# A vision tower on one core: the down projection of the second FFN by row tile, and new orders for all engines

**Profiler page.** How to read it: one execution, slowest core, us unless ns; L and a number is a source line. 1 busy time by engine, 2 the same in 40 slices (tenths; PEclk the granted TensorE clock), 3 DMA queues, 4 the chain that set the end, 5 groups by cost and what they waited for, 6 DMA issues and landing times.

```text
span 331.7 us, 9823 instructions
## 1 busy us (share of the span) xinstructions
PE 304.7 (92%) x3902; PEld 231.1 (70%) x3902; DVE 280.6 (85%) x786; ACT 188.9 (57%) x322; POOL 85.3 (26%) x134
## 2 busy tenths in 40 slices
PE   7999999998998988987999989999799997999845
PEld 6787888886776776666657668767476676588324
DVE  3353899999999999999799989989098998599993
ACT  5234931046859456694376863678459455664623
POOL 6221000451123155144331023622113413032000
PEclk9999999999999999999899999999799998999989
DMA  7997035000000000000000000100000000001101
GB/s 277 420 422 287 0 102 184 0 1 3 2 0 0 4 2 2 2 4 4 2 0 2 3 4 0 59 9 3 4 2 2 2 0 5 3 4 65 65 1 63
DMA packets 5612, 16.70 MB, mean 50 GB/s; under 512 B 528, under 2 KB 2752, under 8 KB 5056
## 3 DMA queue, kind: packets, MB, share of 16 engines
q1 hardware_dynamic: 5344, 15.80, 12.6%
q10 hardware_dynamic: 224, 0.29, 0.2%
HBM read 13.99 MB, written 2.10 MB: 48 GB/s over the span
## 4 chain that ended last, share of the span: by engine, by line
DVE 47%; PE 40%; issue 8%; ACT 2%; POOL 1%; DMA 1%; DVEq 0%; SPq 0%; ACTq 0%; POOLq 0%
DVE o L965 17%; PE banks L616 8%; PE banks L624 7%; PE banks L672 6%; DVE stats L860 5%; DVE z L871 4%; PE banks L816 4%; DVE h L856 4%; PE banks L748 3%; PE banks L720 2%; DVE qs L1056 2%; PE banks L826 2%; PE banks L789 2%; DVE gated L1051 2%; PE banks L835 1%
## 5 line engine op out<-in xcount | busy, mean ns | idle before, releaser
L965 DVE SCALAR_TENSOR_TENSOR o<-v,taps,o 128x64 f32<-128x64 f32 (+14 forms) x240 | 73.3, 379 | 0.0
L672 PE MATMUL banks<-wp_sb,xT 128*128 128x256 f32 x192 | 46.1, 397 | 0.8 <-DMA xT<-in_x 0.8
L412 POOL TENSOR_SCALAR ve<-mv 128x2 f32<-128x2 f32 x32 | 7.9, 246 | 134.6 <-DVE mv L863 134.6
L672 PEld LDWEIGHTS banks<-wp_sb,xT 128*128 128x128 f32 x192 | 37.4, 199 | 6.7 <-DMA xT<-in_x 1.5
L624 PE MATMUL banks<-zT,mixer_sb 128*128 128x256 f32 x128 | 30.8, 385 | 0.0
L624 PE MATMUL banks<-zT,attn_sb 128*128 128x256 f32 x128 | 30.4, 384 | 0.0
L421 POOL TENSOR_TENSOR h<-h,by_row_sb 128x512 f32<-128x512 f32 x16 | 20.4, 1276 | 36.6 <-DVE z L871 36.6
L871 DVE TENSOR_SCALAR z<-h,mv,rstd 128x256 f32<-128x256 f32 x64 | 24.7, 430 | 4.4 <-POOL rstd L415 4.2
L624 PEld LDWEIGHTS banks<-zT,attn_sb 128*128 128x128 f32 x128 | 23.6, 190 | 4.5 <-issue 1.0
L508 ACT ACTIVATE hid<-banks,by_part_sb 128x256 f32<-128x256 f32 x64 | 24.9, 485 | 2.5 <-PE banks L708 2.4
L624 PEld LDWEIGHTS banks<-zT,mixer_sb 128*128 128x128 f32 x128 | 23.5, 190 | 3.6 <-issue 0.4
(11 more groups left out here) (152 smaller groups left out, 626.3 us busy)
## 6 DMA issues: line engine op xcount, KB each, us to landing
xT<-in_x SPq DMA_DIRECT2D x7, 768.0 KB, 4.9
out<-h SPq DMA_DIRECT2D x8, 256.0 KB, 2.1
q_blocks<-in_w_gate_up SPq DMA_DIRECT2D x1, 1024.0 KB, 9.0
gated<-in_w_gate_up SPq DMA_DIRECT2D x1, 1024.0 KB, 10.9
attn_sb<-in_attn SPq DMA_DIRECT2D x1, 1024.0 KB, 8.6
att_blocks<-in_w_down SPq DMA_DIRECT2D x1, 1024.0 KB, 8.7
wp_sb<-in_w_patch SPq DMA_DIRECT2D x3, 256.0 KB, 4.4
xT<-in_x SPq DMA_DIRECT2D x3, 256.0 KB, 4.8
```

What stands on the lines that cost most here:

```text
L672: ins = pe.matmul(banks.at("patch", c)[:, t * HID:(t + 1) * HID], xT[c % XT_BUFS][:, k, tok(t)], wp_sb[:, k, :], start=(k == 0), stop=(k = ...
L965: link(vec.scalar_tensor_tensor(dst[:, :, lag:], src[:, :, 0:SEQ - lag], tap, dst[:, :, lag:], ALU.mult, ALU.add))
```

**Starting point.**

| | before |
|---|---|
| median of 3 runs | 334.02 us (333.84 to 334.17) |
| the profiled execution | 333.65 us, span 331.7 us |
| TensorE (PE) busy | 304.7 us, 92%, 3902 matmuls and as many weight loads |
| VectorE (DVE) busy | 280.6 us, 85%, 786 instructions |
| ScalarE (ACT) busy | 188.9 us, 57% |
| chain that ended last | DVE 47%, PE 40%, issue 8%, ACT 2% |

**Task.**

```python
def _act_quant(x):
    scale = 127.0 / jnp.clip(jnp.max(jnp.abs(x), axis=-1, keepdims=True), 1e-05)
    return jnp.clip(jnp.round(x * scale), -128.0, 127.0) / scale

def _bitlinear(x, w):
    return jnp.einsum('bsi,oi->bso', _act_quant(x), _weight_quant(w))

gate = jax.nn.silu(_bitlinear(x, w_gate))
up = _bitlinear(x, w_up)
return _bitlinear(gate * up, w_down)
...
h = h + _L1_ffn_ref(_layernorm(h, axis=-1), ...)
```

**Modification.** The maximum, the scales, the down projection, the last addition and the store are made by row tile: `qmax` becomes `qm0` and `qm1`, `fin` becomes `fin0` and `fin1`, `db` gets a bank of its own, and each chunk is stored in two halves. One small operation of the scales is fused into its neighbour. The lists of all engines are replaced by new ones, which were made with a count of TensorE's instructions in blocks of 256; only parts of three lists are shown.

```diff
@@ the orders, cut: a stretch and the end of TensorE's, and the ends of ScalarE's and VectorE's @@
...
-    k.5:5 sumsb.4 g3.2:67 u1.6:0 turn1.7:2 ffa.6:56 u1.7:3 spread.4:01 q.5:2 ffb.6:45 u2.6:7 av.3:23 scores.5:01
-    u2b.6 sumsa.5:6 proj.3:4 sumsb.5 av.4:23 ffa.7:01 proj.4:5 spread.5:23 ffb.7:67 turn3.3:4 u2.7:0 v2.6:1
+    u2.6:5 turn3.3:6 q.5:2 u2b.6 vv.5:0 v2.6:7 wo.7:3 g0.3:46 scores.5:12 g1.3:50 turn2.6:7 g2.3:34 turn1.7:6
+    g3.3:57 k.6:0 u1.7:3 q.6:1 ffa.7:45 vv.6:2 t4a.3:6 turn3.4:7 t4b.3:0 sumsa.5:3 ffb.7:12 u2.7:4 g0.4:57
...
-    da.5:6 db.4 db.5 turn3.6:7 g0.6:23 g1.6:50 g2.6:41 g3.6:76 turn3.7:2 g0.7:53 g1.7:40 g2.7:71 g3.7:26 t4a.6:5
-    da.6:4 t4b.6:7 t4a.7:3 t4b.7:1 db.6 da.7:2 db.7
+    turn3.6:1 proj.7:2 g0.6:30 g1.6:45 g2.6:61 g3.6:73 turn3.7:4 g0.7:62 g1.7:71 t4a.5:3 g2.7:40 t4b.5:5 g3.7:71
+    da.5:3 db.5:4 t4a.6:5 t4b.6:7 da.6:0 db.6:6 t4a.7:1 t4b.7:4 da.7:2 db.7:5
...
-    gqb.5 xqt.6 s0.6 s1.6 s2.6 s3.6 xqt.7 s0.7 s1.7 s2.7 s3.7 gqa.6 gqb.6 gqa.7 gqb.7
+    xqt.6 s0.6 s1.6 s2.6 s3.6 xqt.7 s1.7 gqa.5 s2.7 gqb.5 s3.7 s0.7 gqa.6 gqb.6 gqa.7 gqb.7
...
-    fin.2 qn0.5 addproj.6 qn1.5 fin.3 q3.6 addproj.7 fin.4 fin.5 q3.7 m0.6 m1.6 m2.6 m3.6 qmax.6 m0.7 m2.7 m1.7
-    m3.7 qn0.6 qmax.7 qn1.6 qn0.7 qn1.7 fin.6 fin.7
+    addproj.7 m2.6 qn1.5 m3.6 q3.7 qm1.6 m0.6 qn0.5 m1.6 qn1.6 m1.7 qm0.6 m2.7 qn0.6 m3.7 fin1.5 m0.7 qm1.7
+    qm0.7 fin1.6 qn0.7 qn1.7 fin0.5 fin0.6 fin0.7 fin1.7
...
         mad_done = sem("mad_done")
         att_lower = sem("att_lower")
         att_upper = sem("att_upper")
-        scale_ready = sem("scale_ready")
-        quantised = sem("quantised")
+        scale_ready = [sem(f"scale_ready{t}") for t in range(TT)]
+        down_scale = [sem(f"down_scale{t}") for t in range(TT)]
+        quantised = [sem(f"quantised{t}") for t in range(TT)]
         vec_chain = sem("vec_chain")
         out_landed = [sem(f"out_landed{i}") for i in range(H_BUFS)]
 
...
                     sp.dma_start(raw["down"], w_down).then_inc(down_landed, 16)
                 elif op == "lattn":
                     sp.dma_start(attn_sb[:, :, :], attn).then_inc(attn_landed, 16)
-                elif op == "store":
-                    sp.wait_ge(*banks.taken("da", c))
-                    sp.dma_start(out_ch[c, :, :, :], h[c % H_BUFS][:, :, :]).then_inc(out_landed[c % H_BUFS], 16)
+                elif op in ("store0", "store1"):
+                    t = int(op[-1])
+                    sp.wait_ge(*banks.taken(DOWN[t], c))
+                    sp.dma_start(out_ch[c, :, t, :], h[c % H_BUFS][:, t, :]).then_inc(out_landed[c % H_BUFS], 16)
             for i in range(H_BUFS):
-                sp.wait_ge(out_landed[i], 16 * len(range(i, NCHUNK, H_BUFS)))
+                sp.wait_ge(out_landed[i], 16 * TT * len(range(i, NCHUNK, H_BUFS)))
 
         @block.gpsimd
         def _(pool):
...
                 elif op in ("gqa", "gqb"):
                     t = 0 if op == "gqa" else 1
                     if c >= 2:
-                        act.wait_ge(*banks.full("da", c - 2))
+                        act.wait_ge(*banks.full(DOWN[t], c - 2))
                     bank_out(("t4a", "t4b")[t], c, flat2(gated_qT[b][:, t, :, :]), banks.at(("t4a", "t4b")[t], c).bitcast(F16),
                              ACT.Copy, bias=-HALF_ZERO)
 
...
                         ins.then_inc(banks.ready_of(op, c, k), 1)
                 elif op in ("t4a", "t4b"):
                     t = 0 if op == "t4a" else 1
-                    pe.wait_ge(quantised, TT * c + t + 1)
+                    pe.wait_ge(quantised[t], c + 1)
                     bank_free(op, c)
                     bank = banks.at(op, c).bitcast(F16)
                     low_half = gated[b][:, t, :].bitcast(F16).rearrange("p (c w) -> p c w", w=2)
...
                     t = 0 if op == "da" else 1
                     pe.wait_ge(tern_done, 3)
                     pe.wait_ge(*banks.taken(("t4a", "t4b")[t], c))
-                    if t == 0:
-                        bank_free(op, c)
+                    bank_free(op, c)
                     for k in range(FF):
-                        ins = pe.matmul(banks.at("da", c)[:, t * HID:(t + 1) * HID], gated_qT[b][:, t, k, :], wd_q[:, k, :],
+                        ins = pe.matmul(banks.at(op, c)[:, 0:HID], gated_qT[b][:, t, k, :], wd_q[:, k, :],
                                         start=(k == 0), stop=(k == FF - 1))
-                    if t == TT - 1:
-                        ins.then_inc(banks.ready_of("da", c), 1)
+                    ins.then_inc(banks.ready_of(op, c), 1)
 
         @block.vector
         def _(vec):
...
                 elif op == "embed":
                     vec.wait_ge(posb_ready, 1)
                     if c >= H_BUFS:
-                        vec.wait_ge(out_landed[g], 16 * (c // H_BUFS))
+                        vec.wait_ge(out_landed[g], 16 * TT * (c // H_BUFS))
                     add_rows("patch", c, 0, posb[:, None, :].to_broadcast([P, TT, HID]))
                 elif op == "addwo":
                     add_rows("wo", c, 1, h[g][:, :, :])
...
                     vec.wait_ge(*banks.taken(GATE[i], c, 0))
                     vec.wait_ge(*banks.full(GATE[i], c, 1))
                     vec.tensor_tensor(part, part, banks.at(GATE[i], c, 1), ALU.mult).then_inc(banks.out_of(GATE[i], c, 1), 1)
-                elif op == "qmax":
-                    u_scale, m, inv, q_scale, d_scale = (qs[c][:, i, :] for i in (3, 5, 6, 8, 9))
-                    for i in range(4):
+                elif op in ("qm0", "qm1"):
+                    t = int(op[-1])
+                    u_scale, m, inv, q_scale, d_scale = (qs[c][:, i, t:t + 1] for i in (3, 5, 6, 8, 9))
+                    for i in (2 * t, 2 * t + 1):
                         vec.wait_ge(*banks.taken(GATE[i], c, 1))
-                    link(vec.tensor_reduce(m, gated[b][:, :, :], AX.X, ALU.max, apply_absolute_value=True))
-                    settled()
-                    link(vec.tensor_tensor(m, m, u_scale, ALU.mult))
-                    settled()
-                    link(vec.tensor_scalar(m, m, QCLIP, None, ALU.max))
+                    link(vec.tensor_reduce(m, gated[b][:, t, :], AX.X, ALU.max, apply_absolute_value=True))
+                    settled()
+                    link(vec.tensor_scalar(m, m, u_scale, QCLIP, ALU.mult, ALU.max))
                     settled()
                     link(vec.reciprocal(inv, m))
-                    link(vec.tensor_scalar(d_scale, m, 1.0 / 127.0, wmean[:, 2:3], ALU.mult, ALU.mult))
-                    settled(1)
-                    vec.scalar_tensor_tensor(q_scale, inv, 127.0, u_scale, ALU.mult, ALU.mult).then_inc(scale_ready, 1)
+                    vec.tensor_scalar(d_scale, m, 1.0 / 127.0, wmean[:, 2:3], ALU.mult, ALU.mult).then_inc(down_scale[t], 1)
+                    settled()
+                    vec.scalar_tensor_tensor(q_scale, inv, 127.0, u_scale, ALU.mult, ALU.mult).then_inc(scale_ready[t], 1)
                 elif op in ("qn0", "qn1"):
                     t = int(op[-1])
-                    vec.wait_ge(scale_ready, c + 1)
+                    vec.wait_ge(scale_ready[t], c + 1)
                     vec.tensor_scalar(gated[b][:, t, :], gated[b][:, t, :], qs[c][:, 8, t:t + 1], ROUND_HALF,
-                                      ALU.mult, ALU.add).then_inc(quantised, 1)
-                elif op == "fin":
-                    vec.wait_ge(*banks.full("da", c))
-                    for t in range(TT):
-                        ins = vec.scalar_tensor_tensor(h[g][:, t, :], banks.at("da", c)[:, t * HID:(t + 1) * HID],
-                                                       qs[c][:, 9, t:t + 1], h[g][:, t, :], ALU.mult, ALU.add)
-                    ins.then_inc(banks.out_of("da", c), 1)
+                                      ALU.mult, ALU.add).then_inc(quantised[t], 1)
+                elif op in ("fin0", "fin1"):
+                    t = int(op[-1])
+                    down = DOWN[t]
+                    vec.wait_ge(*banks.full(down, c))
+                    vec.wait_ge(down_scale[t], c + 1)
+                    vec.scalar_tensor_tensor(h[g][:, t, :], banks.at(down, c)[:, 0:HID], qs[c][:, 9, t:t + 1], h[g][:, t, :],
+                                             ALU.mult, ALU.add).then_inc(banks.out_of(down, c), 1)
```

More of the change, by code:

```diff
@@ L37 @@
 GATE = ("g0", "g1", "g2", "g3")
+DOWN = ("da", "db")
 BY_PART = {"b_qk": 2 * CT, "decay": CT, "gain": 1, "image_of": QUAD, "spread_to": TT * P, "half_of": GROUP, "causal": SEQ, "identity": P, "b1": FF}
@@ L56 @@
 PE_TEXT = """
[L57 to L66, removed]
@@ L67 @@
-    v.7:7 ffa.4:45 ffa.5:01 ffb.4:23 ffb.5:67 u2.4:4 t4a.0:5 av.2:23 t4b.0:5 u2b.4 proj.2:2 t4a.1:3 v2.4:5
-    t4b.1:0 u2.5:1 scores.3:67 u2b.5 sumsa.3:4 wo.6:3 v2.5:0 sumsb.3 turn2.4:5 da.0:1 da.1:6 k.4:7 spread.3:23
-    db.0 db.1 q.4:5 turn3.2:4 turn2.5:0 vv.4:7 g0.2:23 turn1.6:5 g1.2:41 scores.4:67 wo.7:2 sumsa.4:4 g2.2:31
```

(72 more changed lines are left out.)

**Estimate beforehand.** It took VectorE (full during the convolutions) and TensorE (nearly full afterwards) to share the limit: 334.0 - 4.6 (holes) + 2.0 (split's work) - 0.8 (end) = 330.6 us, 8 times in 10 between 325.5 and 336.0.

**Effect.** The kernel now needs 3.1% more time.

The changed kernel takes 343.11 us (342.46 to 344.26, 4 runs), the kernel before 334.04 us beside it; the ratio is 1.0313, 95% interval 1.0265 to 1.036. Its profiled execution took 342.77 us.

What follows compares the result with a forecast made beforehand.

Steps and rivals of the forecast that it cites:

- Holes in TensorE's work, removed by the new lists, come off the time (minus 4.6 us): TensorE's four waits inside the scores, 143 to 300 us: new orders remove two thirds of 6.9 us, minus 4.6 us.
- The split's work is 5.2 us, and 2.0 us of it are paid: VectorE's maxima and small operations: 0.65 us more a chunk, paid only where VectorE is full, about three of eight chunks.
- The tail shortens by 0.8 us: At the very end, one of two final updates (0.47 us) and part of the last store leave: minus 0.8 us.
- The strongest other side: Score waits only move to other block ends, VectorE pays the split in every chunk: 338.4 us; chance of slower 0.24.

**Why the prediction was wrong.**

- **Main cause.** The split gives VectorE 5.7 us more work, and the new lists have little room for it: maximum and scales took 25.3 us before and take 31.0 us after. With the maxima shortened so that VectorE had no more work than before, and all else as changed, the kernel took 338.38 us in place of 343.11 us: 4.7 of the 9.1 us lost. About 1.1 of these 4.7 us came by way of TensorE's clock, in the last down projections.
- **"Holes in TensorE's work, removed by the new lists, come off the time (minus 4.6 us)" failed.** The holes did shrink: TensorE's waits in the scores between 143 and 300 us fell from 6.9 to 3.0 us, and VectorE's waits for the scores fell from 9.8 to 1.6 us. But the new lists opened other waits of VectorE: 8.2 us before the additions to the residual where it was 3.1 us, 6.3 us before the products of the gate where it was 1.0 us. VectorE's idle time should have fallen for the gain to be real, and it rose from 51.1 to 54.4 us. TensorE in its turn waited 8.3 us for quantised inputs from VectorE.
- **"The split's work is 5.2 us, and 2.0 us of it are paid" was right in the work and wrong in the share.** The work was 5.7 us. The forecast took VectorE's 14.3 us of slack between 143 and 241 us for room into which the extra work would fall. On the old lists that was about right: with the maximum by row tile alone the old lists took 336.2 us, 2.3 us over the kernel before. In the new lists four fifths of what the shortened maxima took off came back as time: 1.3 us for the ten maxima of the first five chunks (3.7 us of work), 3.1 us for the six of the last three (2.2 us of work). So slack belongs to a list, and new lists don't inherit it.
- **"The tail shortens by 0.8 us" had the right sign, and was swamped.** From the end of the last quantising to the end of the span it took 7.4 us before and 7.0 us after, or 5.9 us where 12 extra matmuls had kept the clock at full. But from the transposes of the last chunk's input to the end of the span it took 20.6 us before and 24.2 us after.
- **A term was missing: TensorE's clock.** In VectorE's new list 5.3 us of an earlier chunk's products and maxima stand ahead of the last chunk's addition, which followed the input of the chunk before it directly in the old one, so the last chunk's input comes late. TensorE stood idle for 6.0 us, and the granted clock in the 7.5 us behind was 0.52, near the lower level; before, a pause of 3.4 us stood at another place, and the clock behind it was 0.70 for 5.6 us. With 12 extra matmuls in the pause of 6.0 us the clock stayed at full, the median was 341.27 us, 1.8 us less, and from the transposes to the end it took 21.0 us in place of 24.2 us.
- **The strongest other side was named, 338.4 us, but with half the wrong reason.** It let the waits in the scores move to other block ends, and they didn't; it did have the split paid in every chunk. The clock was not in it either.
- **What stays open.** Fewer table loads on ScalarE brought 1.0 us, within the spread. With VectorE's work, the clock and the table loads all undone the kernel took 335.58 us, 1.0038 of the kernel before (0.9993 to 1.0083). Why the new lists, freed of all that, still gain nothing from TensorE's shorter waits was not tried; the trace of that kernel points to VectorE's waits for TensorE's down projection, 7.1 us where there were 3.1 us.

The Trainium skill, page "VectorE: DVE Perf Modes", section on the TRN2 errata, says that many small tiles pay a fixed cost each, where one large tile pays it once. The trace agrees: 1.205 us for half of a reduction that took 2.281 us, and 0.16 to 0.21 us for operations on one element a lane.

**What to carry to other kernels.**

Before you count a hole in one engine as a gain, ask which engine's idle time must fall for the end to move; here it was VectorE's, and it rose. Splitting a step to shorten a chain pays its fixed costs in every chunk, while the shorter chain helps once, at the end. New orders bring their own waits, table loads and pauses with a lower clock behind them: price an added operation in the new order, not in the slack of the old one.

**What the runs showed of the hardware.**

- The clock follows the pause: after 6.0 us without a matmul the granted share was 0.52 over the next 7.5 us, although TensorE was busy 6.71 us of them; with 12 matmuls in the pause it was 1.00.
- ScalarE's table loads take 1.28 us each, and a new order can change their number: 17 before, 23 after, 7.7 us more. Taking six away moved the median by 1.0 us. The Trainium skill, page "ScalarE: Activation LUTs", section "What ACT_TABLE_LOAD costs", gives 1283 ns for the load; the trace agrees, with a mean of 1283 ns.
- VectorE's normalisation takes longer where GpSimd works beside it. Two of its halves took 1.60 us in the changed kernel beside GpSimd's addition of a bias, against 0.73 to 0.75 us for two with no such neighbour (timelines of VectorE and of GpSimd):

```profile
251.08 1.60 DVE L875 TENSOR_SCALAR z<-h,mv,rstd 128x256 f32<-128x256 f32 x2
```

```profile
250.94 1.26 POOL L427 TENSOR_TENSOR h<-h,by_row_sb 128x512 f32<-128x512 f32 x1
```

All 64 normalisations took 30.3 us after and 24.7 us before. The convolutions' longest group fell meanwhile, from 73.3 to 70.0 us, and over all of VectorE's work but the maxima and scales such differences cancel: its busy time grew by 5.7 us, as much as the split adds.
